# Third attention: the rotation in two pieces over two steps, and the transposed probabilities copied ahead of the next exponential

**Trace summary.** The page is one execution under the profiler, slowest core; times in us unless marked ns, Lnnn a source line. Parts: engine busy times, 40 slices in busy tenths (PEclk is TensorE's granted clock), DMA queues, the critical chain, the costliest instruction groups (busy, mean ns, idle before and its releaser), DMA issues.

```text
span 1250.6 us, 18488 instructions
## 1 busy us (share of the span) xinstructions
PE 1156.1 (92%) x6272; PEld 788.8 (63%) x6276; DVE 731.9 (59%) x2037; ACT 594.0 (47%) x1497; POOL 208.3 (17%) x262
## 2 busy tenths in 40 slices
PE   5989988988999977999999999999999999999999
PEld 4644454523267554666667668877777777776877
DVE  3878726847234279889898853434444444446574
ACT  2735562677832223555555542415555555555140
POOL 3240022521500412010100012010212021110000
PEclk9979999999999999999999999999999999999999
DMA  9001100050222500000000020220000000000001
GB/s 262 4 3 48 49 30 1 23 165 1 85 68 87 179 0 18 13 14 13 10 9 9 9 79 15 81 84 9 26 18 17 18 26 18 18 9 2 0 1 34
DMA packets 26896, 48.66 MB, mean 39 GB/s; under 512 B 3774, under 2 KB 20126, under 8 KB 25734
## 3 DMA queue, kind: packets, MB, share of 16 engines
q1 hardware_dynamic: 24070, 38.13, 9.6%
q0 software_dynamic: 2736, 9.37, 2.6%
HBM read 40.36 MB, written 9.19 MB: 40 GB/s over the span
## 4 chain that ended last, share of the span: by engine, by line
PE 73%; DVE 16%; ACT 6%; issue 4%; POOL 1%; DMA 1%; SPq 0%; ACTq 0%; DVEq 0%; POOLq 0%
PE bank L1137 9%; PE bank L1128 8%; PE bank L1321 8%; PE bank L1132 4%; PE bank L1366 4%; PE bank L1235 4%; PE bank L1316 4%; PE bank L1196 3%; PE bank L1474 2%; PE bank L1041 2%; PE bank L1030 2%; ACT PT L1687 2%; PE bank L1525 2%; PE bank L1492 2%; DVE R L2306 2%
## 5 line engine op out<-in xcount | busy, mean ns | idle before, releaser
L2273 DVE CUSTOM_DVE_ANT_0 bank<-bank,mask_row 128x128 f32<-128x128 f32 (+3 forms) x256 | 126.8, 496 | 147.4 <-PE bank L1128 147.0
L1568 ACT COPY R<-bank 128x512 f32<-128x512 f32 (+5 forms) x175 | 95.2, 555 | 218.6 <-PE bank L1137 123.6
L1716 ACT ACTIVATE R<-bank,nm 128x128 f32<-128x128 f32 (+3 forms) x256 | 136.3, 532 | 115.9 <-DVE nm L2273 114.7
L1128 PE MATMUL bank<-R 128*128 128x512 f32 (+3 forms) x384 | 135.7, 438 | 3.0 <-DVE R L2306 3.0
L1568 ACT COPY PT<-bank 128x128 f32<-128x128 f32 (+3 forms) x256 | 108.5, 425 | 22.8 <-PE bank L1132 22.7
L1132 PE MATMUL bank<-identf,R 128*128 128x128 f32 x640 | 112.3, 274 | 7.1 <-DVE R L2290 6.8
L1132 PEld LDWEIGHTS bank<-identf,R 128*128 128x128 f32 x640 | 79.3, 141 | 38.4 <-DVE R L2290 21.0
L1137 PE MATMUL bank<-PT,R 128*128 128x512 f32 (+3 forms) x256 | 74.7, 435 | 5.9 <-ACT PT L1568 5.9
L1687 ACT ACTIVATE PT<-bank 128x512 f32<-128x512 f32 x128 | 66.5, 608 | 14.1 <-PE bank L1030 14.1
L1137 PEld LDWEIGHTS bank<-PT,R 128*128 128x128 f32 x256 | 47.5, 189 | 35.1 <-issue 15.4
L2175 DVE TENSOR_REDUCE W<-bank 128x1 f32<-128x128 f32 (+3 forms) x128 | 57.0, 486 | 17.9 <-PE bank L907 17.0
(11 more groups left out here) (373 smaller groups left out, 2526.0 us busy)
## 6 DMA issues: line engine op xcount, KB each, us to landing
W<-in_wq SPq DMA_DIRECT2D x32, 128.0 KB, 2.0
W<-in_wo SPq DMA_DIRECT2D x2, 2048.0 KB, 8.0
W<-in_egu SPq DMA_DIRECT2D x1, 2816.0 KB
W<-in_wk SPq DMA_DIRECT2D x20, 128.0 KB, 2.1
R<-xg SPq DMA_DIRECT2D x5, 512.0 KB, 4.6
yg<-R SPq DMA_DIRECT2D x5, 512.0 KB, 3.1
W<-in_wa SPq DMA_DIRECT2D x2, 1024.0 KB, 5.3
W<-in_wb SPq DMA_DIRECT2D x2, 1024.0 KB, 7.2
```

The source lines that it names most:

```text
L1128: return mm(PS[u % 4][:, 0:n], q[:, t * P:n], k[:, 0:n], start=True, stop=True)
L1568: return nc.scalar.copy(dst, src)
L1716: return fn(Pr[c][:, 0:n], PS[c][:, 0:n], ACT.Exp, scale=-1.0, bias=nm[:, c:c + 1], accum_out=esum[:, c:c + 1])
L2273: return dve.tensor_tensor_reduce(out=s[:, 0:n], in0=s[:, 0:n], in1=mask_row[:, SEQ - n:SEQ], scale=-1.0, scalar=-MASKED, op0=ALU.add, op1 ...
```

**Starting point.**

| what | value |
|---|---|
| time before, median of 3 runs | 1250.79 us (1249.23 to 1251.48) |
| time of the profiled execution | 1252.46 us |
| its span in the profile | 1250.6 us |
| PE, DVE, ACT busy, share of the span | 92%, 59%, 47% |
| third attention, stretch 480 to 735 us: PE busy | 237.44 us of 255.00 |
| the same stretch: DVE busy | 220.98 us |
| the same stretch: ACT busy | 138.46 us |

**Task.**

```python
def _L2_attn_ref(x, w_aq, w_ak, w_av, w_ao):
    B, T, M = x.shape
    q = jnp.einsum('bim,ghmd->bghid', x, w_aq)
    k = jnp.einsum('bim,gmd->bgid', x, w_ak)
    v = jnp.einsum('bim,gmd->bgid', x, w_av)
    q = _rope(q)          # even * cos - odd * sin, even * sin + odd * cos
    k = _rope(k)
    qk_mult = jnp.asarray(D_HEAD ** (-0.25), dtype=x.dtype)
    s = jnp.einsum('bghid,bgjd->bghij', q * qk_mult, k * qk_mult)
    s = s - INF_APPROX * mask                 # causal: mask = i < j
    p = jax.nn.softmax(s, axis=-1)
    o = jnp.einsum('bghij,bgjd->bghid', p, v)
    r = jnp.einsum('bghid,ghdm->bim', o, w_ao)
    return r
```

**Modification.** On the scalar engine, `store_pt(u)` comes first in each step, ahead of `exponent(u + 3)`, `store_output` and `store_v`. On the vector engine, `rotate2` is parted in two: `rotate2_first` with the first two of its four instructions stays where the whole was, and `rotate2_last` with the other two is issued in the next step, between `inverse` and `maximum`. A wait for an earlier rotation stands ahead of the first piece.

```diff
                 for u in range(STEPS2):
+                    store_pt(u)
                     if u + 3 < STEPS2:
                         exponent(u + 3)
                     if u % TPB == 0 and u > 0:
                         store_output(u // TPB - 1)
                     if u - 1 in EVENT2:
                         store_v(EVENT2[u - 1])
-                    store_pt(u)
                 store_output(NH * B - 1)
...
-                def rotate2(e, between=None):
+                def rotate2_first(e):
...
                     dve.wait_ge(ca["pj_ps"], e + 1)
+                    if n >= 2:
+                        dve.wait_ge(qk_ready, n - 1)
                     tt(t, x[:, :], rope2[:, 0, :], ALU.mult)
-                    if between:
-                        between()
                     tt(u[0:hf, :], x[hf:, :], rope2[hf:, 1, :], ALU.mult)
+
+                def rotate2_last(e):
+                    kind, b, i, bank = PJ2[e]
+                    if kind == "v":
+                        return
+                    n, x, hf = nth_qk(e), PS[bank], DH // 2
+                    t, u = rope_t[n % 2], rope_u[n % 2]
                     tt(u[hf:, :], x[0:hf, :], rope2[0:hf, 1, :], ALU.mult).then_inc(rope_mul, 1)
                     dve.wait_ge(rope_mul, n + 1)
                     tt(qs[b] if kind == "q" else ks2[i % 2][b], t, u, ALU.add).then_inc(qk_ready, 1)
 
-                rotate2(0, lambda: ln_scale(2, 1))
-                rotate2(1)
-                rotate2(3)
-                rotate2(4)
+                rotate2_first(0)
+                ln_scale(2, 1)
+                rotate2_last(0)
+                for e in (1, 3, 4):
+                    rotate2_first(e)
+                    rotate2_last(e)
...
                 for u in range(STEPS2):
                     if u + 2 < STEPS2:
                         inverse(u + 2)
+                    if u - 1 in EVENT2:
+                        rotate2_last(EVENT2[u - 1])
                     if u + 4 < STEPS2:
                         maximum(u + 4)
                     if u in EVENT2:
-                        rotate2(EVENT2[u])
+                        rotate2_first(EVENT2[u])
```

**Predicted.** The change could win at most PE's waits: 10.2 us of `values` and 6.8 us of `turn`. Key units' 3 us plus 3 us from other waits, less 3 us of losses, gave 3 us faster: 1247.6 us, between 1242.5 and 1253.5.

**Effect.** The kernel needs nearly the same time, 0.25% less.

The changed kernel took 1247.54 us in the median of 22 runs, the kernel before 1250.68 us: a ratio of 0.9975, with a 95% interval from 0.9965 to 0.9985, or 3.1 us less (1.9 to 4.4).

The account below looks back on a forecast made before the run.

Parts of the forecast that it names:

- 3 us of losses: In the loop: 2 us from value's copies coming later in six units, and about 1 us from the late widest exponential.
- the first term: In the six key units of the third attention: about 0.5 us kept for each, 3 us.
- PE's waits on the copied probabilities go, about 7 us in six key units.: In key units: with the copy first on ACT, the 1.18 us wait of `values` goes, about 7 us in six.
- The end of the rotation comes behind an inverse, so the projection waits some 0.4 us more in a key unit.: In key units: the rotation's last multiplication, which frees bank 7, follows an inverse; the next projection waits some 0.4 us more.
- Each key unit keeps 0.5 us, 3 us in all.: In the six key units: about 0.5 us of the removed wait is kept for each, 3 us.
- 3 us from the last units and from `turn`.: In the loop: 3 us more of PE's waits go, from the last units and `turn` no longer behind a whole rotation.
- Value units lose 2 us, since the value's copy comes later.: In six units: the value's copy follows `store_pt`, so the query projection behind it waits some 0.35 us, 2 us in all.
- The late widest exponential costs 1 us, or 4 us on the other side.: Exponential waits for next unit's `turn`: about 1 us; otherwise 4 us over 20 units without key or value, about 1255; slower 0.23.

**Why the predicted time was right, and where its sum was wrong.**

The change made the kernel faster by two edits of like size, and the prediction had only one of them. On the scalar engine, the copy of the transposed probabilities ahead of the next exponential made the kernel 0.9978 of before when done alone, with 2.1 us less in the attention's loop. On the vector engine, a piece of the first rotation moved ahead of the layer norm's scaling made it 0.9982 alone, with 2.4 us less in the stretch ahead of the loop. The two together, without the rotations parted in the loop, gave 0.9962, and the whole change 0.9975 (3.1 us). The forecast was 3 us: 3 us kept in the units that also project a key (key units), 3 us more from other waits, less 3 us of losses. The time came out right in part by luck: of the first term 0.2 us was there, the losses came to 0.9 us and not where they were put, and a gain ahead of the loop that had no term, 1.8 us in the trace, made up for the rest.

- *PE's waits on the copied probabilities go, about 7 us in six key units.* Right. All such waits fell from 10.2 to 0.7 us, and the scalar engine's order alone does it; with it alone the key units lose 7.6 us.
- *The end of the rotation comes behind an inverse, so the projection waits some 0.4 us more in a key unit.* Right. It waited 0.66 us in place of 0.24 in one key unit and 1.02 in place of 0.29 in another; over the loop such waits were 4.9 us in eight, in place of 1.0 us in four.
- *Each key unit keeps 0.5 us, 3 us in all.* Wrong, and this is the step that failed in the loop. From one start of `values` (the product of probabilities and values that ends a unit) to the next the six key units went from 59.66 to 55.37 us, but the six units behind them went from 42.28 to 46.34 us: 0.2 us was kept, less than the 0.3 us by which three kernels with the same loop differ there. The prediction said that the vector engine is tight in the key unit, and then counted the gain within that unit alone. Over a key unit and the unit behind it the vector engine has the same work in another order, and it waited for other engines for only 5.1 of the 101.9 us of the six pairs, 3.1 us after the change. So PE meets that work again one unit later, at the unit's last `turn` (the transposition), for 0.71 us. With the keys' rotations cut to 64 of 512 columns the six pairs took 93.4 us in place of 101.7 us, and the loop lost 7.8 us.
- *3 us from the last units and from `turn`.* About right in size, 2.5 us, but not all from there. Ten units with only a query projection stand away from the keys: they lost 1.3 us together. The two units before the last one lost 1.3 us, the stretch from them to the last `values` grew by 0.9 us, and the first unit, where PE's wait for the copy went too, lost 0.8 us. The prediction had also read that a unit with only a query projection leaves PE no idle time. That held for the unit that it looked at, right behind a key unit; in each of the ten PE had waited 0.30 to 0.74 us for `turn`.
- *Value units lose 2 us, since the value's copy comes later.* Wrong. They took 8.57 to 8.59 us before and after. In the unit shown the copy ended 0.48 us before the projection behind it began, and 0.05 us after the change: it used up slack that was there, and the prediction had put that slack at nothing.
- *The late widest exponential costs 1 us, or 4 us on the other side.* Not in the units where it was expected: of those ten units six went from 7.42 to between 7.27 and 7.33 us, and none grew by more than 0.01 us. A loss of this kind showed once, in the last unit. There the copy of a unit's output now stands behind the copy of the transposed probabilities and the widest exponential, and the output projection waits 1.39 us for it in place of 0.44 us.
- *The stretch ahead of the loop.* Missing in the sum. There one multiplication of the first rotation changed places with the layer norm's scaling, and the prediction had no term for it. Before, the sums of the first two rotations met two subtractions of GpSimd and took 2.69 and 1.83 us; after, each began ahead of the subtraction that it had met, and they took 0.97 and 0.72 us. With the subtractions made short and the old order kept, the sums took 0.80 and 0.69 us and the stretch shrank by 2.3 us, so it is the meeting that cost the time.

The parted rotation itself won nothing that shows. Alone in the loop it made the loop 1.7 us longer (ratio 1.0013, 1.0000 to 1.0026), since the projections wait for the rotation's later end and `turn` waits for copies, 5.3 us that were not there before. Beside the scalar engine's order, the loop took 262.9 us with it and 262.4 us without. Whether the kernel would be truly faster without it is open: the intervals of the two ratios overlap.

**What to carry to other kernels.**

A wait removed inside one unit can come back in the next. Before counting it, look at how long the tightest engine waits for others over that unit and the one behind it: here the vector engine waited 0.89 us in two units of 17.08 us, and the change won 0.25 us there, though 1.2 us of waiting had gone from PE in the first of them. Read every moved instruction in a diff, also those that look like a tidied call, and ask what else runs at its new time. An order that puts a copy that is ready ahead of a step that may have to wait takes the wait off all that reads the copy (9.5 of 10.2 us here); then look for what now stands behind both, which here cost 0.95 us in the last unit.

**What the runs showed of the hardware.**

A sum of the vector engine over 128 x 512 numbers with both inputs in SBUF took 2.69 us where it began 0.20 us behind a subtraction of GpSimd, and 0.69 us alone; products with one input in PSUM took 0.68 us beside the same subtraction. The Trainium skill, page "SBUF — State Buffer", section "Who interferes with whom", says that a vector instruction with two SBUF inputs contends with a GpSimd instruction that reads SBUF, and that the order of issue decides which of the two is blocked. This case's traces agree: both slow sums ended some 0.55 us behind the end of the subtraction, and where the sum had begun 0.50 us ahead, GpSimd's subtraction took 2.67 us in place of 2.34 us. The waits of the vector engine don't show such a meeting: it lies in the length of the sum itself.
